# Attention heads: value products of two steps issued together in every even step, with room for the exponentials of three steps

## What was changed

`values` is called for two steps, s-2 and s-1, in every even step, in place of one step in every step. The buffer of exponentials has six slots of a head pair (three steps) in place of four (two steps); the two new slots lie in the memory of `gel` and `prod`, which the feed forward layers use. The wait of an exponential for its slot follows: it waits for the value products of three steps back.

```diff
-EBUFS = 4
+EBUFS = 6
...
-        gel, prod = sb("gel", [P, 2, 2, HID]), sb("prod", [P, 2, 2, HID])
+        with nc.sbuf_tensor("gel", [P, 2, 2, HID], F32) as gel, nc.sbuf_tensor("prod", [P, 2, 2, HID], F32) as prod:
+            pass
+        eb_more = sb("eb_more", [P, 2, 2 * S])
...
+        def eb_of(n):
+            return eb[:, n, :] if n < 4 else eb_more[:, n - 4, :]
...
-                n = 2 * s + pair
-                if not (at_first(i) and n < EBUFS):
-
-                    act_e.wait_ge(m["pv_done"], gs + (pair - EBUFS) // 2 + 1)
+                n = 2 * gs + pair
+                if n >= EBUFS:
+
+                    act_e.wait_ge(m["pv_done"], (n - EBUFS) // 2 + 1)
...
-                    if half == 0 and (s >= 1 or finish):
+                    if half == 0 and s % 2 == 0 and (s >= 2 or finish):
+                        values(i, s - 2)
                         values(i, s - 1)
...
             second_words = ff_words(2)
+            values(B - 1, STEPS - 2)
             values(B - 1, STEPS - 1)
```

More of the change, by code:

```diff
@@ L1007, in exponentials @@
                     act_e.wait_ge(m["st_ps"], key + 1)
-                    act_e.activation(eb[:, n % EBUFS, h * S:(h + 1) * S], bank[KEY_BANKS[key % 3]][:, :],
+                    act_e.activation(eb_of(n % EBUFS)[:, h * S:(h + 1) * S], bank[KEY_BANKS[key % 3]][:, :],
                                      ACT.Exp, scale=SCALE_B).then_inc(m["st_exp"], 1)
@@ L1631, in values @@
                 for hh in range(GH):
-                    n = 2 * s + hh // 2
+                    n = 2 * (i * STEPS + s) + hh // 2
                     last = pe.matmul(bank[6][32 * hh:32 * hh + 32, :], va[:, t, g * GH + hh, :],
-                                     eb[:, n % EBUFS, (hh % 2) * S:(hh % 2 + 1) * S], start=t == 0, stop=t == T - 1,
+                                     eb_of(n % EBUFS)[:, (hh % 2) * S:(hh % 2 + 1) * S], start=t == 0, stop=t == T - 1,
                                      tile_position=(0, 32 * hh))
```

## The computation

```python
q = q * hm; k = k * hm; v = v * hm
energy = jnp.einsum('nhqd,nhkd->nhqk', q, k)
attention = jax.nn.softmax(energy / jnp.sqrt(jnp.float32(hd)), axis=-1)
out = jnp.einsum('nhqk,nhkd->nhqd', attention, v)
```

## Baseline

| | before |
|---|---|
| time, median of 3 runs | 1036.5 us (1034.43 to 1038.39) |
| the profiled execution's own time | 1032.13 us |
| its span | 1030.2 us |
| PE busy (TensorE matmul) | 886.2 us (86%) |
| DVE busy (VectorE) | 704.8 us (68%) |
| ACT busy (ScalarE) | 586.2 us (57%) |
| PE's share of the chain that ended last | 63% |
| DVE's share of that chain | 18% |
| first and last value product starts at | 349.2 us and 854.5 us |

### Its profile

The page is one execution under the profiler, slowest core; times in us unless marked ns, Lnnn a source line. Parts: engine busy times, 40 slices in busy tenths (PEclk is TensorE's granted clock), DMA queues, the critical chain, the costliest instruction groups (busy, mean ns, idle before and its releaser), DMA issues.

```text
span 1030.2 us, 16643 instructions
## 1 busy us (share of the span) xinstructions
PE 886.2 (86%) x4850; PEld 577.0 (56%) x4850; DVE 704.8 (68%) x1808; ACT 586.2 (57%) x1264; POOL 475.9 (46%) x615
## 2 busy tenths in 40 slices
PE   4778776898997999999999999899999998999950
PEld 2345443687885555545555455455455546888840
DVE  3898888556464778777887778877777745555642
ACT  4786764463451477666666666566676665544420
POOL 1557667462561434435448354163251502215565
PEclk9887876799997799999999999999999999999985
DMA  8986001243435335061351623405235102335452
GB/s 299 402 329 247 18 16 36 77 119 88 127 101 169 132 111 191 26 213 65 119 173 44 212 64 118 157 21 192 77 101 174 62 3 60 91 96 136 119 138 69
DMA packets 92838, 128.62 MB, mean 125 GB/s; under 512 B 10768, under 2 KB 63376, under 8 KB 88336
## 3 DMA queue, kind: packets, MB, share of 16 engines
q1 hardware_dynamic: 74480, 68.22, 20.1%
q0 software_dynamic: 17408, 58.74, 18.1%
q10 hardware_dynamic: 864, 0.60, 0.2%
HBM read 71.94 MB, written 59.77 MB: 128 GB/s over the span
## 4 chain that ended last, share of the span: by engine, by line
PE 63%; DVE 18%; POOL 5%; issue 5%; DMA 4%; ACT 3%; SPq 1%; POOLq 0%; DVEq 0%; ACTq 0%
PE banks L1601 10%; PE banks L1633 10%; PE banks L1621 8%; PE banks L1554 7%; PE banks L1334 4%; PE banks L1528 4%; PE banks L1529 4%; PE banks L1530 3%; PE banks L1540 3%; DVE mpad_even L729 3%; DVE mpad_odd L729 3%; PE banks L1340 2%; DMA res<-in_x 2%; POOL ybuf L1171 2%; PE banks L1642 1%
## 5 line engine op out<-in xcount | busy, mean ns | idle before, releaser
L1008 ACT ACTIVATE wstage<-banks 128x512 f32<-128x512 f32 x512 | 273.3, 598 | 141.1 <-PE banks L1621 138.7
L1601 PE MATMUL banks<-room 128*128 128x512 f32 x512 | 230.1, 458 | 22.4 <-issue 8.0
L729 DVE TENSOR_REDUCE mpad_even<-banks 128x1 fp32r<-128x512 f32 x256 | 163.3, 683 | 66.4 <-PE banks L1601 65.8
L1621 PE MATMUL banks<-qpm,room 128*128 128x512 f32 x512 | 202.7, 400 | 1.3 <-ACT wstage L1008 1.2
L729 DVE TENSOR_REDUCE mpad_odd<-banks 128x1 fp32r<-128x512 f32 x256 | 162.8, 682 | 21.3 <-PE banks L1601 20.5
L1171 POOL DMA_INDIRECT ybuf<-ys,yslots x128 | 122.6, 958 | 98.6 <-DMA ys<-yrow 48.2
L1601 PEld LDWEIGHTS banks<-room 128*128 128x128 f32 x512 | 99.7, 195 | 111.7 <-DVE mpad_odd L729 45.2
L1633 PE MATMUL banks<-wstage 128*32 128x512 f32 x1024 | 136.4, 605 | 1.9 <-ACT wstage L1008 1.9
L1154 POOL DMA_INDIRECT xs<-xn_ff,slots x96 | 94.5, 984 | 67.9 <-DVE slots L469 40.7
L697 DVE TENSOR_TENSOR prod<-banks,gel 128x512 f32<-128x512 f32 x84 | 57.9, 689 | 92.2 <-ACT gel L981 92.1
L1621 PEld LDWEIGHTS banks<-qpm,room 128*128 128x128 f32 x512 | 97.2, 191 | 21.4 <-ACT wstage L1008 8.5
(11 more groups left out here) (175 smaller groups left out, 1389.1 us busy)
## 6 DMA issues: line engine op xcount, KB each, us to landing
room<-kd POOLq DMA_DIRECT2D x32, 1024.0 KB, 6.7
xs<-yrow SPq DMA_DIRECT2D x9, 2048.0 KB, 14.5
xin<-xs SPq DMA_DIRECT2D x168, 64.0 KB
ys<-yrow SPq DMA_DIRECT2D x42, 256.0 KB, 2.4
room<-qd POOLq DMA_DIRECT2D x32, 256.0 KB, 4.7
qd<-qh SPq DMA_DIRECT2D x64, 64.0 KB
kd<-kh SPq DMA_DIRECT2D x64, 64.0 KB
res<-in_x SPq DMA_DIRECT2D x8, 256.0 KB, 5.9
```

What stands on the lines that cost most here:

```text
L729: dve.tensor_reduce(mpad[group % 2][:, at % T, hh, ONE:ONE + 1], scored[:, :], AX.X, ALU.max, negate=True).then_inc(m["sc_max"], 1)
L1008: act_e.activation(eb[:, n % EBUFS, h * S:(h + 1) * S], bank[KEY_BANKS[key % 3]][:, :], ACT.Exp, scale=SCALE_B).then_inc(m["st_exp"], 1)
L1601: pe.matmul(bank[SCORE_BANKS[n % 3]][:, :], qp[:, g, t * P:(t + 1) * P], kp[:, hh, g, :], start=True, stop=True).then_inc(m["sc_ps"], 1)
L1621: pe.matmul(bank[KEY_BANKS[n % 3]][:, :], kp[:, hh, g, t * P:(t + 1) * P], qpm[:, g % 2, :], start=True, stop=True).then_inc(m["st_ps"], 1)
```

## On the chip

New time over old: 1.0166, so slower.

| | before | after |
|---|---|---|
| time, median | 1036.46 us (4 runs, 1034.43 to 1038.39) | 1054.34 us (4 runs, 1046.19 to 1059.59) |
| ratio to before | 1 | 1.0166, 95% interval 1.0096 to 1.0235 |
| the profiled execution's own time | 1032.13 us | 1052.9 us |
| its span | 1030.2 us | 1051.1 us |
| mean granted clock of TensorE | 0.931 | 0.917 |

The change made the kernel slower by 1.7%, and the interval lies wholly above 1. Of the 20.9 us by which the span grew, 17.8 us lie between the first and the last value product (523.1 against 505.3 us), so in the heads.

What follows compares the result with a forecast made beforehand. TensorE was taken to set the pace in the heads, VectorE's maxima close behind; 64 pairs saving 0.2 to 0.34 us give 13 to 22 us, about half given back, some 7 us less: 1029 us, range 1015 to 1043 us.

Steps and rivals of the forecast that it cites:

- a double set saves two changes of width and the drain between two sets: TensorE in the heads: each pair of value-product sets saves 0.2 to 0.34 us, 13 to 22 us over 64 pairs.
- nothing is added by the six slots for exponentials: ScalarE in the heads: slots of three steps leave its exponentials free of new waits, so no time is added.
- would give back about half of the gain: VectorE's maxima in the heads: idling up to 1 us per pair of steps takes back some 7 us.
- side work lies in nearly every pair of steps: In the heads: side work lets VectorE catch up on its maxima, so only about half of the gain is lost.
- starvation behind every double set: Rival: VectorE starves behind each double set, each of 64 pairs loses 0.2 us net, about 1049 us; slower had chance 0.24.

## Afterwards

### Why the prediction was wrong

It forecast 1029 us, faster; 1054.34 us were measured, against 1036.46 us before. The main cause is TensorE's clock, which fell to half behind two stalls of each sequence that the new order of issue had made longer: with useless products in these stalls, which leave the waits as long as they were, the clock stayed up and the changed kernel took 1040.74 us. The other 11.7 us between forecast and measurement are gain of the double sets that the longer waits themselves and delays at VectorE's maxima took.

- That a double set saves two changes of width and the drain between two sets, 0.2 to 0.34 us per pair, was right, at the upper end: two steps' sets with their changes of width took 2.97 us in place of 3.32 us, 0.35 us per pair and 22 us in all.
- That nothing is added by the six slots for exponentials was right: with the slots alone, and one set in every step as before, the kernel took 1035.78 us against 1035.51 us.
- That VectorE, with 2.73 us of maxima per step, would give back about half of the gain, some 7 us, behind the double sets was right in kind. TensorE's waits for maxima rose from 2.3 to 8.5 us (without one long wait that both kernels have and without a stall of step 10), and such a count holds only a part of each delay. With maxima over half of the scores and the stalls filled, double sets were 7.5 us faster than single ones; with whole maxima and the stalls filled, 2.5 us slower. So roughly 10 us of the gain hang on VectorE's maxima.
- The step that failed is that side work lies in nearly every pair of steps "and lets VectorE catch up". The side work is where the order of issue did its harm, because TensorE waits in it for other engines. In step 13 of the 16 of a sequence the sums of a group used to be turned to rows right behind a set of value products, which had given VectorE time. With the set moved to the even step they come behind score products, VectorE normalises them only after two more maxima, and TensorE stands still for 1.44 in place of 0.68 us. In step 10 TensorE comes to the next sequence's keys and waits 1.57 to 2.61 us for them in place of 0.93 to 1.36. That is 10.6 us more in the two places together (14.0 + 8.65 against 8.0 + 4.1 us).
- What was left out altogether is what such a stall does to TensorE's clock, and that is the main cause of the outcome. Behind these stalls the granted clock fell from 1.00 to 0.50, 2.4 to 1.2 GHz, ten times in the heads, for 3.4 us each: 34 us at half speed, by estimate up to 17 us of time. A sequence with two falls took 68.5 us, one without 65.2. With six and four useless products added in the two stalls the clock stayed at 1.00 there, and the kernel went from 1054.34 to 1040.74 us; four and two in the shorter stalls of the kernel before, whose clock doesn't fall there, gained nothing (1038.26 us, ratio 1.0014, interval 0.9991 to 1.0037). With just step 12's value products issued alone in step 13, as before the change, the stall there was 0.68 us again, no fall followed it, and the kernel took 1041.88 us.

The Trainium skill, "TensorE: Matmul & The Clock Gate", section "HAM oscillation — how this bites in real kernels", tells of a kernel whose waits for a DMA let the clock fall, so that the work behind them starts at half speed. The stretch of the changed kernel from 511.3 us on, at 0.50 behind a stall of 1.57 us, agrees in kind, behind a shorter wait than the 3 to 5 us of that kernel. The Trainium skill, "TensorEngine Tiling (Array Packing)", section "Key Properties", says that a change of the tiling mode drains TensorE; the 0.33 us that separate a value product from its neighbour of full width, against 0.23 us between two full ones, agree.

The rival that the prediction named, starvation behind every double set with 1049 us, came close in time but is not the main cause: it cannot explain that products added on TensorE, with VectorE's work unchanged, make the kernel faster by 13.6 us. The books of the profiled spans: -22 us for the widths, +10.6 us for the two stalls, +17 us for the clock, and so some 15 us for the rest of the 20.9 us. No run measured that rest apart. Delays of score products, which wait for maxima, can be counted in a sequence without falls (411.38 to 476.61 us). Outside step 10 six of its score products start 0.35 to 0.95 us behind the key product ahead of them in place of 0.23, 2.3 us too late together; in a sequence of the kernel before (414.69 to 479.19 us) three do, at 0.53 to 0.75 us, 1.1 us together. The trace names a maximum at four of the six and at one of the three. That is 1.2 us more per sequence, by estimate 9 us in eight; what the other 6 us are stays open. One such delay in these lines of the changed kernel's timeline of TensorE:

```profile
605.30 0.40 PE L1627 MATMUL banks<-qpm,room 128*128 128x512 f32 x1
605.99 0.50 PE L1607 MATMUL banks<-room 128*128 128x512 f32 x1 [0.29 <-DVE mpad_odd L735]
```

The distance is 0.69 in place of 0.23 us, and only 0.29 us count as idle. Why the keys come late in step 10 is argued only: their load hangs on a chain over all engines from the preparation of the next sequence, which faster value products don't shorten. No run started that chain earlier.

### What to carry to other kernels

When a set of products moves within the order of issue, look not only at its own cost but at what it stood in front of: it may have been the pause in which another engine caught up before a side result was needed. A stall of TensorE costs more than its length when the clock falls behind it, so compare the granted clock of the stretches behind stalls before and after, and test it by filling the stall with useless products. A saving on the busiest engine is worth what the next engine and the next load leave of it: here VectorE's maxima and the keys of the next sequence took most of 22 us.

### What the runs showed of the hardware that was not expected

The length of a stall alone doesn't decide whether the clock falls. In the changed kernel the clock fell behind stalls of 1.57 us in step 10 and 1.43 us in step 13 of one sequence, and not behind 1.64 and 1.45 us in those of the sequence before it, which ran at 1.00 throughout, nor behind the 2.19 us of the first step 10. In the changed kernel with its two stalls filled, a third stall, of 2.83 us at 670.33 us, was followed by no fall, while the kernel before had one at the same place, behind a stall of 3.57 us at 669.59 us. The four executions of the changed kernel spread from 1046.19 us at a mean clock of 0.928 to 1059.59 us at 0.914.
